# First layer's norms, recurrent stage and channel mix as one pipeline of eight chunks and five places

## The diff under test

The modulation of both layers is a phase of its own. The three phases' work becomes one, `phase_mix`, written out in 12 steps: in step t, chunk t is in its norms, chunk t-1 is projected, chunk t-2 is in the recurrence, chunk t-3 in the output projection and its norm, and chunk t-4 in the hidden layer. The recurrence goes by halves of the channels, so that one set of 512 columns is reused; many buffers that held both sequences now hold one chunk. Roots and their reciprocals are a power of -0.5 on GpSimd. The weights of the phase behind (`ffw`) are now loaded at that phase's beginning.

```diff
--- before.py
+++ after.py
-def phase_norms(kit, S, soon):
+def phase_modulation(kit, S, soon):
...
                 for l in range(2):
                     sp.dma_start(cT[:, l], blocks(ins[f"cT{l}"])).then_inc(c_in, 16)
-                sp.dma_start(wmod[:, 0], blocks(ins["L0_wmod"])).then_inc(w_in[0], 16)
+                for l in range(2):
+                    sp.dma_start(wmod[:, l], blocks(ins[f"L{l}_wmod"])).then_inc(w_in[l], 16)
                 sp.dma_start(ident[:], ins["ident"]).then_inc(loads, 16)
...
                 for e in soon:
                     e.issue(sp)
...
+                sp.wait_ge(loads, 16)
...
+NK = B * NC
+class RootNorm:
+    def __init__(self, r, name):
+        self.st = r.sb(name + "st", [P, CT, 6])
+        self.mv = r.sb(name + "mv", [P, CT, 2])
+        self.rs = r.sb(name + "rs", [P, CT])
+        self.power = r.sb(name + "power", [P, CT])
+        self.mean_ready, self.root_ready, self.count = r.sem(name + "mean_ready"), r.sem(name + "root_ready"), 0
+    def root(self, pool, n):
+        pool.wait_ge(self.mean_ready, n)
+        pool.tensor_scalar(self.rs[:], self.mv[:, :, 1], EPS, None, ALU.add)
+        pool.drain()
+        pool.tensor_tensor(self.rs[:], self.rs[:], self.power[:], ALU.pow).then_inc(self.root_ready, 1)
+        pool.drain()
+    def stats(self, dve, c, src, src_ready=None):
+        for j in range(CT):
+            last = dve.bn_stats(self.st[:, j], src(j))
+            if j == 0 and src_ready is not None:
+                last.then_inc(src_ready, 1)
+        c.link(last)
+        for j in range(CT):
+            last = dve.bn_aggr(self.mv[:, j], self.st[:, j])
+        last.then_inc(self.mean_ready, 1)
+        self.count += 1
+        dve.drain()
+    def scaled(self, dve, c, out, src, scale, shift):
+        for j in range(CT):
+            last = dve.scalar_tensor_tensor(out(j), src(j), self.mv[:, j, 0:1], scale, ALU.subtract, ALU.mult)
+        c.link(last)
+        dve.wait_ge(self.root_ready, self.count)
+        for j in range(CT):
+            last = dve.scalar_tensor_tensor(out(j), out(j), self.rs[:, j:j + 1], shift, ALU.mult, ALU.add)
+        c.link(last)
+    def apply(self, dve, out, src):
+        dve.wait_ge(self.root_ready, self.count)
+        for j in range(CT):
+            last = dve.tensor_scalar(out(j), src(j), self.mv[:, j, 0:1], self.rs[:, j:j + 1], ALU.subtract, ALU.mult)
+        return last
...
+def phase_mix(kit, S, kvw, cmw):
+        kv = r.sb("kv", [P, 2, 2, KD, CH])
+        sr = r.sb("sr", [P, 2, KD, CH])
+        st = r.sb("st", [P, 3, CH + 1])
+        carry = r.sb("carry", [P, B, KD, 3, 1])
+        pm = r.sb("pm", [P, CH])
+        ex = r.sb("ex", [P, 4, CH])
+        yc = r.sb("yc", [P, KD, CH])
+        xres = r.sb("xres", [P, CT, D])
+        x1 = r.sb("x1", [P, 2, CT, D])
+        n2 = r.sb("n2", [P, CT, D])
+        h2T = r.sb("h2T", [P, B, KD, CH + 1])
+        xm = r.sb("xm", [P, 2, KD, CH])
+        sg = r.sb("sg", [P, CT, D])
+        nn, cn = RootNorm(r, "n"), RootNorm(r, "c")
+        pK = r.ps("pK", [P, 2, CH])
+        pA = pO[:].rearrange("p a (j d) -> p (a j) d", d=D)
...
+        STAGES = 5
+        HALF = KH // 2
...
+                for t in range(NK + STAGES - 1):
+                    if 0 < t < NK:
+                        i, s = chunk(t)
+                        sp.wait_ge(x_used, t)
+                        sp.dma_start(xin[:], x_d[s, i]).then_inc(x_in, 16)
+                    if live(t - 4):
+                        i, s = chunk(t - 4)
+                        if t > 4:
+                            sp.wait_ge(x_done, t - 4)
+                        sp.dma_start(xres[:], x_d[s, i]).then_inc(res_in, 16)
+            @block.tensor
...
+                pe.wait_ge(mixed, 1)
+                for t in range(NK + STAGES - 1):
+                    if live(t - 4):
+                        for o in range(HALF):
+                            hidden(t - 4, o)
+                    if live(t - 3):
+                        out_project(t - 3)
+                    if live(t - 1):
+                        project(t - 1, 0)
+                    if live(t - 4):
+                        for o in range(HALF, KH):
+                            hidden(t - 4, o)
+                        receptance(t - 4)
+                    if live(t - 3):
+                        turn_c(t - 3)
+                    if live(t - 1):
+                        project(t - 1, 1)
+                        project(t - 1, 2)
+                    if live(t):
+                        turn_n(t)
+                    if live(t - 4):
+                        for j in range(CT):
+                            back(t - 4, j)
...
+                def weights(k, h):
+                    act.wait_ge(ex_ready, KD * k + h + 1)
+                    ee = ex[:].rearrange("p a n -> p (a n)")
+                    act.preload_act_table_set("natural_log_exp_and_others")
+                    act.activation(ee, ee, ACT.Exp).then_inc(e_ready, 1)
+                def inverse(k, h):
+                    act.wait_ge(den_ready, KD * k + h + 1)
+                    act.activation(ex[:, 3], ex[:, 1], ACT.Ln).then_inc(ln_done, 1)
+                    act.wait_ge(ln_done, KD * k + h + 1)
+                    act.activation(ex[:, 3], ex[:, 3], ACT.Exp, scale=-1.0).then_inc(inv_ready, 1)
+                def relus(k, half):
+                    for o in range(HALF * half, HALF * half + HALF):
+                        act.wait_ge(fk_done, KH * k + o + 1)
+                        act.activation(kf[:, o], pF[:, o % 2], ACT.Relu).then_inc(fk_free, 1)
+                    act.drain().then_inc(relu_ready, 1)
+                def receptance(k):
+                    act.wait_ge(r_done, k + 1)
+                    if k:
+                        act.wait_ge(x_done, k)
+                    act.activation(sg[:], pA, ACT.Sigmoid).then_inc(sg_ready, 1)
+                def projected(k, n):
+                    if n == 0 and k >= 2:
+                        act.wait_ge(y_ready, k - 1)
+                    for o in range(KD):
+                        act.wait_ge(proj_done, (3 * k + n) * KD + o + 1)
+                        out = sr[:, k % 2, o] if n == 2 else kv[:, k % 2, n, o]
+                        act.activation(out, pK[:, o], ACT.Sigmoid if n == 2 else ACT.Copy).then_inc(pK_free, 1)
+                    if n == 2:
+                        act.drain().then_inc(kv_ready, 1)
...
+                for t in range(NK + STAGES - 1):
+                    if live(t - 2):
+                        weights(t - 2, 0)
+                    if live(t - 4):
+                        relus(t - 4, 0)
+                    if live(t - 1):
+                        projected(t - 1, 0)
+                    if live(t - 2):
+                        inverse(t - 2, 0)
+                    if live(t - 4):
+                        relus(t - 4, 1)
+                        receptance(t - 4)
+                    if live(t - 3):
+                        turned_2(t - 3)
+                    if live(t - 2):
+                        weights(t - 2, 1)
+                    if live(t - 1):
+                        projected(t - 1, 1)
+                        projected(t - 1, 2)
+                    if live(t):
+                        turned_h(t)
+                    if live(t - 2):
+                        inverse(t - 2, 1)
...
+                pool.memset(nn.power[:], -0.5)
+                pool.drain()
+                pool.memset(cn.power[:], -0.5)
+                pool.drain()
+                for t in range(NK + STAGES - 1):
+                    if live(t):
+                        nn.root(pool, 3 * t + 1)
+                        nn.root(pool, 3 * t + 2)
+                    if live(t - 3):
+                        cn.root(pool, t - 2)
+                    if live(t):
+                        nn.root(pool, 3 * t + 3)
...
+                def norm_first(k):
+                    s = chunk(k)[1]
+                    dve.wait_ge(x_in, 16 * (k + 1))
+                    nn.stats(dve, c, lambda j: xin[:, j])
+                    if k:
+                        dve.wait_ge(hT_ready, k)
+                    nn.scaled(dve, c, lambda j: w[:, j], lambda j: xin[:, j],
+                              rows[:, 0, s, SCALE * D:(SCALE + 1) * D], rows[:, 0, s, SHIFT * D:(SHIFT + 1) * D])
+                    nn.stats(dve, c, lambda j: w[:, j], x_used)
+                def norm_second(k):
+                    at = tile0(k)
+                    if k == 0:
+                        dve.wait_ge(loads, 32)
+                    nn.scaled(dve, c, lambda j: x0[:, at + j], lambda j: w[:, j], ln0[:, 0], ln0[:, 1])
+                    nn.stats(dve, c, lambda j: x0[:, at + j])
+                    nn.apply(dve, lambda j: w[:, j], lambda j: x0[:, at + j]).then_inc(n3_ready, 1)
+                def wkv_open(k, h):
+                    s, kt = chunk(k)[1], kv[:, k % 2, 0, h]
+                    if h == 0:
+                        dve.wait_ge(kv_ready, k + 1)
```

(192 more changed lines are left out.)

532 lines of the change are left out of this document (127 added, 405 removed).

## What the kernel has to compute

```python
h = _layernorm(x) * (1 + ca) + sa
x = x + ga * _L0_attn_ref(h, ...)
# _L0_attn_ref:
x = _ln(x, ln0_w, ln0_b)
h = _ln(x, ln1_w, ln1_b)
xx = _time_shift(h)
xk = h * tmk + xx * (1 - tmk)          # xv, xr alike
k, v = xk @ Wk.T, xv @ Wv.T
sr = sigmoid(xr @ Wr.T)
def step(carry, kv_t):                 # along the 2048 positions
    aa, bb, pp = carry
    ww = u + kt
    p = maximum(pp, ww)
    e1, e2 = exp(pp - p), exp(ww - p)
    y = (e1 * aa + e2 * vt) / (e1 * bb + e2)
    ww2 = pp + w
    p2 = maximum(ww2, kt)
    e1, e2 = exp(ww2 - p2), exp(kt - p2)
    return ((e1 * aa + e2 * vt, e1 * bb + e2, p2), y)
x = x + (sr * y) @ Wo.T
h2 = _ln(x, ln2_w, ln2_b)
xx2 = _time_shift(h2)
xk2, xr2 = h2 * cmk + xx2 * (1 - cmk), h2 * cmr + xx2 * (1 - cmr)
kf = square(relu(xk2 @ Wfk.T))
return x + sigmoid(xr2 @ Wfr.T) * (kf @ Wfv.T)
```

## Baseline

| | |
|---|---|
| time, median of 3 runs | 3241.8 us (3238.36 to 3242.26) |
| profiled execution: its own time, its span | 3250.03 us, 3248.0 us |
| TensorE busy, of the span | 2530.0 us (78%) |
| VectorE busy | 1935.1 us (60%) |
| ScalarE busy | 1334.4 us (41%) |
| GpSimd busy | 61.8 us (2%), 196 instructions |

### Its profile

The page is one execution under the profiler, slowest core; times in us unless marked ns, Lnnn a source line. Parts: engine busy times, 40 slices in busy tenths (PEclk is TensorE's granted clock), DMA queues, the critical chain, the costliest instruction groups (busy, mean ns, idle before and its releaser), DMA issues. The chain is left out here.

```text
span 3248.0 us, 50253 instructions
## 1 busy us (share of the span) xinstructions
PE 2530.0 (78%) x14847; PEld 1402.0 (43%) x14847; DVE 1935.1 (60%) x4192; ACT 1334.4 (41%) x2972; POOL 61.8 (2%) x196
## 2 busy tenths in 40 slices
PE   3188559995989765999999999994377887668796
PEld 1133236663556431343343434433245554445564
DVE  6849944444121446888778778836734469962323
ACT  2134323331332340766666666671245554412212
POOL 0000000000000001000000000001000000000000
PEclk7588779997999885999999999997689998868889
DMA  2100010000000123111011111001000000000000
GB/s 82 55 0 0 0 39 14 13 13 13 1 0 0 39 96 83 33 34 37 22 32 31 27 28 31 2 2 35 0 1 1 1 1 1 1 30 1 26 0 26
DMA packets 76464, 69.07 MB, mean 21 GB/s; under 512 B 18454, under 2 KB 74006, under 8 KB 76230
## 3 DMA queue, kind: packets, MB, share of 16 engines
q1 hardware_dynamic: 72966, 64.47, 6.8%
q10 hardware_dynamic: 3264, 1.77, 0.2%
HBM read 48.72 MB, written 16.78 MB: 20 GB/s over the span
## 5 line engine op out<-in xcount | busy, mean ns | idle before, releaser
L1384 DVE TENSOR_REDUCE att_mx<-att_MX 128x1 f32<-128x512 f32 (+3 forms) x1280 | 705.0, 605 | 146.6 <-DVEq L1382 119.8
L1371 ACT ACTIVATE att_Pr<-att_ST 128x512 f32<-128x512 f32 (+3 forms) x1280 | 581.4, 541 | 303.4 <-ACTq L1370 286.5
L1253 PE MATMUL att_MX<-att_K,att_Q 48*128 48x512 bf16 (+3 forms) x1280 | 347.5, 362 | 78.1 <-PEq L1252 68.4
L1277 PE MATMUL att_ST<-att_Q,att_K 51*128 51x512 bf16 (+7 forms) x2560 | 341.0, 349 | 12.2 <-PEq L1275 10.2
L1297 PE MATMUL att_OV<-att_Pr,att_Vg 128*32 128x512 f32 (+3 forms) x2560 | 303.9, 547 | 0.1
L1253 PEld LDWEIGHTS att_MX<-att_K,att_Q 48*128 48x128 bf16 x1280 | 99.8, 94 | 391.4 <-issue 372.4
L1277 PEld LDWEIGHTS att_ST<-att_Q,att_K 51*128 51x128 bf16 (+1 forms) x2560 | 140.4, 94 | 97.7 <-issue 51.4
L712 PE MATMUL cmx_pF<-cmx_xm,cmw_Wfk 128*128 128x512 f32 x256 | 130.5, 658 | 22.5 <-PEq L710 22.5
L922 PE MATMUL ffn_pF<-ffn_fT,ffn_w1T 128*128 128x512 f32 x256 | 118.3, 619 | 17.3 <-PEq L920 17.3
L721 PE MATMUL cmx_pO<-cmw_Wfv,cmx_kf 128*128 128x256 f32 x512 | 114.6, 380 | 7.2 <-PEq L719 7.2
L634 ACT ACTIVATE cmx_kf<-cmx_pF 128x512 f32<-128x512 f32 x64 | 38.2, 597 | 180.0 <-ACTq L633 180.0
(11 more groups left out here) (330 smaller groups left out, 4109.1 us busy)
## 6 DMA issues: line engine op xcount, KB each, us to landing
qk_pieces<-qkv_piece SPq DMA_DIRECT2D x48, 256.0 KB, 2.8
att_Q<-qk_pieces SPq DMA_DIRECT2D x384, 32.0 KB, 1.8
att_K<-qk_pieces SPq DMA_DIRECT2D x336, 32.0 KB, 1.8
nrm_xin<-in_x SPq DMA_DIRECT2D x8, 512.0 KB
cmx_xin<-in_x SPq DMA_DIRECT2D x8, 512.0 KB, 3.9
out<-x SPq DMA_DIRECT2D x8, 512.0 KB, 2.9
nrm_wmod<-in_L_wmod SPq DMA_DIRECT2D x2, 1536.0 KB, 9.7
ffw_w<-in_w SPq DMA_DIRECT2D x2, 1024.0 KB, 6.4
```

The source lines that it names most:

```text
L1253: mm = pe.matmul(MX[:, (u[0] + half) % 3, 0:cols], Q[k, 0, mxg[1], c, p, rr * P:(rr + 1) * P], K[k, 0, mxg[1], w, p, 0:cols], start=True, ...
L1277: mm = pe.matmul(ST[:, 2 * p + half, r0:], K[k, part, eg[1], n // CT, p, n % CT * P:(n % CT + 1) * P], Q[k, part, eg[1], c, p, r0:], start ...
L1371: act.activation(Pr[:, e % 2, 2 * half + p, r0:], ST[:, 2 * p + half, r0:], ACT.Exp).then_inc(p_ready, 1)
L1384: return dve.tensor_reduce(mx[:, c % 2, half, p, rr, w:w + 1], MX[:, (u[0] - 1) % 3, 0:cols], AX.X, ALU.max)
```

## Measured

The kernel now needs 1.7% less time.

| | before | after |
|---|---|---|
| time, median of the timed runs | 3240.52 us (3238.36 to 3242.26) | 3188.43 us (3183.83 to 3189.45) |
| profiled execution: its own time, its span | 3250.03, 3248.0 us | 3183.83, 3182.0 us |
| first instruction of the phase behind (`bin_s`, ScalarE) | at 776.0 us | at 728.6 us |

The ratio is 0.9834, with a 95% interval of 0.9822 to 0.9847: 52 us faster, where 81 were forecast. Between the two profiled executions, whose spans differ by 66.0 us, 47.4 us lie ahead of the phase behind, where the change acts, and 18.6 us behind it, where both kernels do the same work: that part took anything from 2453 to 2472 us in the eight traces of this case.

A forecast was written before the change was run, and what follows sets the result against it. VectorE (about 59 us a chunk) and TensorE (62 us) were taken to bound the pipeline; start, filling, full and draining steps made 680 us, plus 10 for the load: 690 against 771, so 3161 us, range 3105 to 3215.

The forecast's parts named there:

- the worth of the roots: Roots on GpSimd: about 1 to 2 us each with their semaphores, judged by its small operations of 0.22 us.
- the start: Before the pipeline: modulation of both layers and all weights, put at 42 us.
- the load: Next phase's 2 MB of weights, hidden before: adds about 10 us at 206 GB/s.
- where the stages before end: Kernel before: norms, recurrent stage and channel mix, one after another, end at about 771 us.
- the lengths of the steps: Pipeline steps: filling 25, 23, 50 and 58 us; full 4 x 72 = 288; draining 62, 52, 43 and 37.
- The other steps: Filling steps put at 25, 23, 50 and 58 us, and the last two draining steps at 43 and 37.
- a wait of the hidden layer: Full steps: the second hidden half waits behind the first inverse; a reason for 72 us over some 60 us.
- halving the recurrent work: Recurrence on VectorE: twelve operations of 1.22 us become twelve pairs of 0.69 us, nearly 2 us a chunk more.
- The other side: Engines wait for each other every step: full steps 90 us, others 6 us more, about 3280 us; slower had chance 0.06.

## Afterwards

### Why the prediction had the sign and not the size

The forecast was 3161 us, 81 us faster; it came out at 3188 us, 52 us faster, inside the range of 3105 to 3215. Below, a full step is one of the four in which all five places of the pipeline (norms, projection, recurrence, output projection, hidden layer) have a chunk; draining steps are the four behind them. Kernels changed further are compared with 3242.6 us before and 3188.4 us after.

**The main cause of the gain.** What VectorE does (471.5 us ahead of the next phase before, and 475.0 us after, summed from the windows) and what TensorE does (528.3 and 528.8 us) now overlaps, where it stood in three stages: the same work ends at 728.6 instead of 776.0 us. That mechanism was forecast. But it needs both parts of the change, the pipeline and the roots as powers on GpSimd. With the roots put back on ScalarE the pipeline took 3229.9 us, 13 us less than before; with the roots alone changed in the three stages the kernel took 3223.7 us, 19 us less; with both it took 3188.4 us. So the pipeline is worth 13 us without the powers and 35 us with them, and the powers 19 us in the three stages and 41 us in the pipeline. With square roots there, ScalarE, which works in order for all five places, did 33 more table loads of 1.28 us and was busy for 36.1 instead of 28.6 us of a full step, and TensorE's waits for relus grew from 59.7 to 88.1 us. VectorE's own waits for roots were nearly the same (29.6 and 25.5 us), and its reciprocals took 5.6 us. How much of the 41 us each of these makes was not taken apart, and the square roots were tried in one place of ScalarE's order only.

**Missed: the worth of the roots.** The prediction gave GpSimd's roots a cost of 1 to 2 us each, and no gain. The cost was right (the power took 1.04 us, the addition 0.23, and VectorE waited 1.6 us for each of 16). What it left out is that the roots which they replace cost more, in either form of the kernel. The forecast's sum has no term for roots at all: a step was put at one length from the engines' busy times.

**Right: the start and the load.** The pipeline started at 42.5 us (42 forecast). The load of the next phase's weights stood open between the pipeline's end at 718.8 us and 728.6 us (issued at 720.5), 9.8 us, where before 0.9 us lay between the two phases: 9 us more, and 10 were forecast.

**Missed by 5 us: where the stages before end.** The forecast took 771 us for it, which is where TensorE's last product ends (770.4 us). VectorE still gated and added until 775.2 us, and the next phase began at 776.0 us, so the time to be saved was 5 us larger.

**Missed: the lengths of the steps.** This is the step that failed. The four full steps were put at 72 us each and took 76.5, 77.5, 76.3 and 77.8: 20 us more. The two behind them were put at 62 and 52 us, with no working given, and both took 72: 30 us more. The other steps took 12 us less than forecast, 11 of them in the last two. 20 + 30 - 12 = 38 us, and a start 0.5 us late, are the whole miss of the stage (718.8 against 680 us). The next phase began 39 us later than forecast (728.6 against 690). The whole time was short of the forecast by 29 us only: the stages before were 5 us longer than taken, and the medians differ by 5 us more than the two traces do at the next phase's start. The length of a full step was worked out as the busiest engine's time and some margin, but in the first two draining steps VectorE was busy for 44.6 and TensorE for 59.7 and 47.7 of 72 us. What set them was a ring through all three engines: VectorE's addition of the residual ends the step, its opening of the recurrence comes next in its order, then ScalarE's table load and exponentials, and only then the hidden layer's relus, for which TensorE stood idle for 10.0 us and VectorE for up to 11.1 us. The prediction named a wait of the hidden layer, but another one (the second half of its blocks, behind the inverse of the recurrence), and as a part of a margin. That one showed only once the first was taken away. With the first four relus ahead of the exponentials in ScalarE's order the kernel took 3159.9 us, 29 us less, and the first two draining steps 62.3 and 61.3 us; there TensorE waited 6.9 to 7.3 us for the second half's relus in three of the full steps. The hidden layer's second product goes through two places in PSUM, and TensorE waited until VectorE had read one. With four places and no such wait the kernel took 3156.3 us, 32 us less, and the full steps 70.6 to 71.7 us. With both it took 3126.3 us, and the full steps 67.5 to 68.3 us. So a changed order of one engine's work and one wait less on a buffer, with the same amount of work, gave 62 us, more than the 29 us that were missing.

**Right: halving the recurrent work costs little.** Twelve operations went from 1.22 us to pairs of 0.68 to 0.69 us, forecast as nearly 2 us a chunk; with squares in blocks of 2048 and without the reciprocals, VectorE's whole work of the stage grew by only 3.5 us.

**The other side.** By the forecast, a time slower than before needed a power far slower than 0.22 us and steps of 90 us. The power was nearly five times slower at 1.04 us. Computing each power twice made a full step 81.3 us, with 3208 us in all: still faster than before.

### What to carry to other kernels

The length of a step of this pipeline was not the busiest engine's work but the longest ring of hand-overs in the written orders; follow for each engine what stands in its order ahead of the item that another engine waits for, above all in filling and draining steps, where no engine is full and the ring shows bare. In an in-order engine try work that is ready at the step's start ahead of work that waits for another engine (29 us here), and look again afterwards, as the next wait on the ring may be of the same kind. Taking a small operation off a shared engine that changes tables for it can be worth more than the pipeline around it (41 us against 35 us here), so time each part of such a change alone.

### What the runs showed of the hardware

- A power on GpSimd takes 1.04 us for 128x4 elements, where an addition of the same size takes 0.23 us. Two of the powers, beginning at 103.9 and 155.4 us, took 2.02 us, and the additions before them 0.78 us; both times the addition began together with a product of two tiles on VectorE, and the power with a scan there. What slowed them was not tried.
- A table load of ScalarE takes 1.28 us, and the function behind it begins at once: in the pipeline with square roots, the exponentials end at 377.66, the load runs from 377.68 to 378.96, and the root begins at 378.98 us.

```profile
375.75 1.91 ACT L551 ACTIVATE mix_ex<-mix_ex 128x2048 f32<-128x2048 f32 x1
377.68 1.28 ACT L326 ACT_TABLE_LOAD   x1
378.98 0.30 ACT L326 ACTIVATE mix_nrs<-mix_nmv,mix_npower 128x4 f32<-128x4 f32 x1
```

  The Trainium skill (ScalarE: Activation LUTs, What ACT_TABLE_LOAD costs) states about 1283 ns for the load, which this agrees with, and about 1380 ns of drain with it, 2.66 us in all for a change of set. No gap of that size stands in these rows; a change cost 1.3 us here.
- The granted clock of TensorE, here a mean between its two levels of 1.2 and 2.4 GHz, followed its waits: 0.79 in the second draining step, where it was busy for 47.7 of 72.1 us; 0.97 in the first one with the relus ahead, busy for 58.4 of 62.3 us, with the same matmuls as at 0.91 before.
